# Gathering the visible keys of a block-sparse attention layer: 198 keys for each query tile in place of all keys up to its own block

## The edit

Each of the query tiles 1 to 3 gets a list of 198 keys: the 6 multiples of 64 below 384 (those that lie inside the window are masked off), the 64 keys before its block, and its own 128 keys. The first tile keeps its 128. The keys are copied into `kT` in this order, one list for each query tile, when they leave PSUM: seven copies in place of one. For the values, the 70 keys outside the own block ("far") are gathered from the latent `ck` as it leaves PSUM (`far_copy`, and the same for the low part on VectorE), and a new job `far` multiplies them with the value weights. Transposes, copies and products with V then take two parts, the own block and the far 70, and minima, exponentials and divisions are 198 wide. The mask shrinks to 512x198.

```diff
+        self.local = tag == "l1a"
+        self.width = (P, WIN, WIN, WIN) if self.local else tuple(P * c for c in chunks_by_tile)
+        self.parts = (1, 2, 2, 2) if self.local else chunks_by_tile
+NG_KEYS, HALFB = 6, 64
+FAR = NG_KEYS + HALFB
+WIN = FAR + P
...
+                    if is1 and s - PROJ0 - NT == 2:
+                        todo.append(("far", NG, 0))
...
+                def project_far(bn, ps):
+
+                    pe.wait_ge(ckl_done, bn + 1)
+                    for q in range(3):
+                        for m, (l, r) in enumerate(passes(farh, farl, wh, wl)):
+                            mm = pe.matmul(ps[0:FAR, q * P:(q + 1) * P], l[:, q, :],
+                                           r[:, o_kv + P:o_kv + 2 * P], start=(m == 0), stop=(m == 2))
+                    mm.then_inc(proj_done, 1)
...
-                    w = P * L.nkeys[qt]
+                    w = L.width[qt]
...
-                        mm = pe.matmul(out, q, kT[:, hg % 2, 0:w], start=True, stop=True)
+                        k0 = P + (qt - 1) * WIN if qt else 0
+                        mm = pe.matmul(out, q, kT[:, hg % 2, k0:k0 + w], start=True, stop=True)
...
-                    for c in range(L.nkeys[qt]):
-                        mm = pe.transpose(psT[m % 2][:, c * P:(c + 1) * P], prob[:, m % NP, c * P:(c + 1) * P],
-                                          R.ident[:])
+                    for c in range(L.parts[qt]):
+                        k0 = (FAR if qt and c == 0 else 0) if is1 else c * P
+                        mm = pe.transpose(psT[m % 2][:, c * P:(c + 1) * P], prob[:, m % NP, k0:k0 + P], R.ident[:])
...
+                            if is1 and c == 1:
+                                v, rows = VF[0:FAR, hg % VS, qt - 1, :], FAR
+                            else:
+                                v, rows = V[:, hg % VS, qt if is1 else c, v0:v0 + HD], P
                             mm = pe.matmul(psO[o][row:row + HD, qt * P:(qt + 1) * P],
-                                           V[:, hg % VS, c, v0:v0 + HD], PT[:, j, c * P:(c + 1) * P],
+                                           v, PT[0:rows, j, c * P:(c + 1) * P],
...
+                def far_copy(far, ps):
+
+                    act.activation(far[:, :, 0:NG_KEYS], ps[:, None, 0:NG_KEYS * HALFB:HALFB].to_broadcast(
+                        [P, 3, NG_KEYS]), ACT.Copy)
+                    act.activation(far[:, :, NG_KEYS:FAR],
+                                   ps[:, HALFB:HALFB + 3 * P].rearrange("p (q c) -> p q c", c=P)[:, :, 0:HALFB],
+                                   ACT.Copy)
+
+                def k_copy(slot, ps):
+
+                    act.activation(kT[:, slot, 0:P], ps[0:SW, 0:P], ACT.Copy)
+                    for q in range(3):
+                        w0 = P + q * WIN
+                        act.activation(kT[:, slot, w0:w0 + NG_KEYS], ps[0:SW, 0:NG_KEYS * HALFB:HALFB], ACT.Copy)
+                        op = act.activation(kT[:, slot, w0 + NG_KEYS:w0 + WIN],
+                                            ps[0:SW, q * P + HALFB:q * P + HALFB + HALFB + P], ACT.Copy)
+                    return op
...
+                    if is1:
+                        act.activation(VF[0:FAR, hg % VS], farv[0:FAR, :, c0:c0 + HD], ACT.Copy)
                     act.activation(V[:, hg % VS], rawv[:, :, c0:c0 + HD], ACT.Copy).then_inc(v_done, 1)
```

More of the change, by code:

```diff
@@ L307, in attention @@
         qT = S.sb("qT", [SW, 4, T], F32R)
-        kT = S.sb("kT", [SW, 4 if is0 else 2 * L.nks, T], F32R)
+        kT = S.sb("kT", [SW, 4 if is0 else 2 * L.nks, P + 3 * WIN if is1 else T], F32R)
         V = S.sb("V", [P, VS, NT, L.VW])
@@ L322, in attention @@
         if L.masked:
-            mask = S.sb("mask", [P, NT, T])
+            mask = S.sb("mask", [P, NT, L.width[-1]])
         beat = S.sb("beat", [P, NP])
@@ L338, in attention @@
             ckl = S.sb("ckl", [P, T], F32R)
+            farh = S.sb("farh", [P, 3, FAR], F32R)
+            farl = S.sb("farl", [P, 3, FAR], F32R)
+            farv = S.sb("farv", [P, 3, P])
+            VF = S.sb("VF", [P, VS, 3, L.VW])
             wmod = S.sb("wmod", [P, 2, NK, C])
@@ L383, in attention @@
         OUT_AT = (9, 10, 11, 20) if is0 else (12, 13, 14, 15)
-        NRAW = NT if is0 else NT + 2
+        NRAW = NT if is0 else NT + 3 if is1 else NT + 2
         NSMALL = 3 if is1 else 2
@@ L440, in attention @@
                  + ([("v", 0, 0), ("v", 0, 1)] + [("proj", 1, t) for t in range(NT)] if is0 else
-                    [("kv", 0, 0), ("kv", 0, 1)])
+                    [("kv", 0, 0), ("kv", 0, 1)] + ([("far", 0, 0)] if is1 else []))
                  + ([] if is0 else [("k", 0, i) for i in range(L.nks)]))
@@ L592, in run @@
                         freed[i] = [(raw_done, NRAW * bn + (NT + x + 1))]
+                    elif kind == "far":
+                        project_far(bn, psA[i])
+                        freed[i] = [(raw_done, NRAW * (bn + 1))]
                     elif kind == "k":
@@ L657, in weigh @@
                         pe.wait_ge(ol_done, b * NG * NO + u // NT * NO)
-                    nk = L.nkeys[qt]
+                    nk = L.parts[qt]
                     for c in range(nk):
@@ L754, in run @@
                         act.wait_ge(ck_mm, bn + 1)
+                        far_copy(farh, psA[i])
                         act.activation(ckh[:], psA[i][:], ACT.Copy).then_inc(ckh_done, 1)
@@ L764, in run @@
                         kv_copy(b, hg, x, psA[i], start)
+                    elif kind == "far":
+                        act.wait_ge(proj_done, NRAW * (b + (1 if hg == NG else 0)) + NRAW)
+                        act.activation(farv[0:FAR], psA[i][0:FAR, 0:3 * P].rearrange("p (q c) -> p q c", c=P),
+                                       ACT.Copy).then_inc(raw_done, 1)
                     elif kind == "k":
@@ L767, in run @@
                         act.wait_ge(kT_mm, L.nks * g + (x + 1))
-                        act.activation(kT[:, slot, :], psA[i][0:SW, :], ACT.Copy).then_inc(kT_done, 1)
+                        if is1:
+                            k_copy(slot, psA[i]).then_inc(kT_done, 1)
+                        else:
+                            act.activation(kT[:, slot, :], psA[i][0:SW, :], ACT.Copy).then_inc(kT_done, 1)
                     elif kind == "q":
@@ L773, in exps @@
                 def exps(b, n):
-                    w = P * L.nkeys[n // 4 % NT]
+                    w = L.width[n // 4 % NT]
                     act.wait_ge(min_done, b * NTILE + (n + 1))
@@ L782, in pT_copy @@
                     u, j = divmod(m, 4)
-                    w = P * L.nkeys[u % NT]
+                    w = P * L.parts[u % NT]
                     act.wait_ge(pT_mm, b * NTILE + (m + 1))
@@ L944, in rope_half @@
                     if i == 0:
-                        v.wait_ge(raw_done, NRAW * (b + hg // NG + 1))
+                        v.wait_ge(raw_done, NRAW * (b + hg // NG) + NT + 2)
                     x4, r4 = head_view(of_group(hg), 0, nh), head_view(rot, 0, nh)
@@ L1017, in run @@
                         v.wait_ge(ckh_done, bn + 1)
+                        far3 = psA[i][:, HALFB:HALFB + 3 * P].rearrange("p (q c) -> p q c", c=P)[:, :, 0:HALFB]
+                        glob = psA[i][:, None, 0:NG_KEYS * HALFB:HALFB].to_broadcast([P, 3, NG_KEYS])
+                        v.tensor_tensor(farl[:, :, 0:NG_KEYS], glob, f32(farh[:, :, 0:NG_KEYS]), ALU.subtract)
+                        v.tensor_tensor(farl[:, :, NG_KEYS:FAR], far3, f32(farh[:, :, NG_KEYS:FAR]), ALU.subtract)
                         v.tensor_tensor(ckl[:], psA[i][:], f32(ckh[:]), ALU.subtract).then_inc(ckl_done, 1)
@@ L1189, in batch @@
                         pool.wait_ge(rinv_done, b * U + (u + 1))
-                        w = P * L.nkeys[u % NT]
+                        w = L.width[u % NT]
                         for j in range(4):
@@ L2003, in layout @@
               | (n[None, :] // P > n[:, None] // P))
-    d["sparse_mask"] = np.where(hidden, np.float32(-1e30), np.float32(0.0))
+    seen = np.zeros((T, WIN), bool)
+    for q in range(NT):
+        rows, near = slice(q * P, (q + 1) * P), q * P - HALFB
+        if q == 0:
+            seen[rows, 0:P] = ~hidden[rows, 0:P]
+        else:
+            far = np.arange(NG_KEYS) * HALFB
+            seen[rows, 0:NG_KEYS] = ~hidden[rows][:, far] & (far < near)
+            seen[rows, NG_KEYS:WIN] = ~hidden[rows, near:near + HALFB + P]
+    d["sparse_mask"] = np.where(seen, np.float32(0.0), np.float32(-1e30))
     d["inv_freq"] = (1.0 / np.float32(10000.0) ** (np.arange(0, 64, 2, dtype=np.float32) / np.float32(64))
```

## What the kernel has to compute

```python
def _sparse_mask(T):
    idx = jnp.arange(T)
    blk = idx // 128
    future_block = blk[None, :] > blk[:, None]
    outside_window = jnp.abs(idx[None, :] - idx[:, None]) > 64
    global_visible = jnp.broadcast_to((idx % 64 == 0)[None, :], (T, T))
    return outside_window & ~global_visible | future_block

h = layernorm(x) * (1.0 + scale) + shift
q = h @ Wq.T                      # (4, 512, 16 heads, 32)
c_kv = h @ Wkd.T                  # (4, 512, 128)
k, v = c_kv @ Wku.T, c_kv @ Wvu.T # (4, 512, 4 heads, 32)
q, k = rope(q), rope(k)
scores = einsum(q, k) / sqrt(32)
scores = where(mask, -inf, scores)
y = einsum(softmax(scores), v)
return x + y @ Wo.T
```

## The kernel as it stood

| | before |
|---|---|
| time, median of 3 runs | 2983.79 us (2979.62 to 2985.05) |
| span of the profiled execution | 2973.1 us |
| PE (TensorE matmuls) busy | 2498.1 us, 84% |
| DVE (VectorE) busy | 1685.8 us, 57% |
| ACT (ScalarE) busy | 1242.6 us, 42% |
| POOL (GpSimd) busy | 945.5 us, 32% |
| first and last score product of the second layer (L626) | start at 1235.7 and 1685.4 us |
| `l1a_psT` transposes (L644) | x640, 134.5 us busy |
| `l1a_prob` minima (L1031) | x256, 122.1 us busy |
| `l1a_prob` exponentials (L777) | x256, 143.2 us busy |

### Profiler output for the unedited kernel

One profiled execution on the slowest core, in us unless ns is written; L12 is line 12 of the kernel. 1 busy time (PEld: TensorE's weight loads), 2 busy tenths in 40 slices (PEclk: granted clock), 3 DMA queues, 4 the chain that ended last, 5 costly groups with the idle time before them and its releaser, 6 DMA issues. The chain is left out here.

```text
span 2973.1 us, 49050 instructions
## 1 busy us (share of the span) xinstructions
PE 2498.1 (84%) x16368; PEld 2035.7 (68%) x16368; DVE 1685.8 (57%) x4627; ACT 1242.6 (42%) x2856; POOL 945.5 (32%) x982
## 2 busy tenths in 40 slices
PE   5879789788589999698788848889879999996787
PEld 4767677676478887576656537767668888885565
DVE  2777776677653443557675656576453333333866
ACT  1565565566421111556666636556441111112443
POOL 0233233243366666123233302233202112120422
PEclk8989899899799999678778969989989999997888
DMA  5000000000200100200000000000010010001000
GB/s 207 18 2 1 9 2 9 1 2 8 86 15 29 43 0 0 78 30 1 2 1 1 1 33 1 1 0 1 21 44 22 22 43 21 0 0 46 1 28 29
DMA packets 15747, 63.81 MB, mean 21 GB/s; under 512 B 2589, under 2 KB 2845, under 8 KB 10549
## 3 DMA queue, kind: packets, MB, share of 16 engines
q1 hardware_dynamic: 15540, 61.24, 5.7%
HBM read 57.00 MB, written 4.23 MB: 21 GB/s over the span
## 5 line engine op out<-in xcount | busy, mean ns | idle before, releaser
L777 ACT ACTIVATE l0a_prob<-l0a_prob,l0a_nmin 128x512 f32<-128x512 f32 x256 | 185.7, 726 | 199.8 <-DVE l0a_nmin L1031 199.6
L1553 POOL TENSOR_TENSOR l2m_hidl<-l2m_hid,l2m_hidh 128x512 fp32r<-128x512 f32 x64 | 100.8, 1575 | 482.5 <-DVE l2m_hidh L1529 482.5
L1195 POOL TENSOR_TENSOR l0a_prob<-l0a_prob,l0a_rinv 128x512 f32<-128x512 f32 x64 | 66.7, 1042 | 524.1 <-DVE l0a_rinv L1038 524.1
L1421 ACT ACTIVATE l2m_gate<-l2m_psG 128x512 f32<-128x512 f32 x64 | 38.3, 598 | 452.7 <-PE l2m_psU L1362 452.7
L1524 DVE TENSOR_TENSOR l2m_hid<-l2m_gate,l2m_psU 128x512 f32<-128x512 f32 x64 | 44.0, 688 | 300.1 <-ACT l2m_gate L1421 300.1
L777 ACT ACTIVATE l1a_prob<-l1a_prob,l1a_nmin 128x128 f32<-128x128 f32 (+3 forms) x256 | 143.2, 560 | 89.3 <-DVE l1a_nmin L1031 87.4
L644 PE MATMUL l0a_psT<-res_ident,l0a_prob 128*128 128x128 f32 x1024 | 167.0, 288 | 11.5 <-ACT l0a_PT L787 11.4
L1031 DVE CUSTOM_DVE_ANT_0 l0a_prob<-l0a_psS,l0a_mask 128x512 f32<-128x512 f32 x256 | 173.2, 687 | 2.6 <-issue 1.6
L1572 POOL TENSOR_TENSOR res_X<-res_X,l0m_share 128x512 f32<-128x512 f32 x128 | 162.3, 1295 | 26.2 <-DVE l0m_share L1513 25.0
L644 PE MATMUL l1a_psT<-res_ident,l1a_prob 128*128 128x128 f32 x640 | 134.5, 314 | 37.2 <-ACT l1a_PT L787 34.7
L1425 ACT ACTIVATE l0m_hid<-l0m_psG,l0m_b1c 128x512 f32<-128x512 f32 x64 | 44.2, 690 | 286.8 <-PE l0m_psG L1362 283.6
(11 more groups left out here) (374 smaller groups left out, 7859.7 us busy)
## 6 DMA issues: line engine op xcount, KB each, us to landing
l2m_stage<-in_l2m_w SPq DMA_DIRECT2D x8, 1536.0 KB, 6.9
l0m_stage<-in_l0m_w SPq DMA_DIRECT2D x8, 1024.0 KB, 4.8
cond_w<-in_wmod SPq DMA_DIRECT2D x6, 1024.0 KB, 5.9
res_X<-in_x SPq DMA_DIRECT2D x4, 1024.0 KB, 11.6
l0a_prob<-in_l0a_w SPq DMA_DIRECT2D x4, 1024.0 KB, 6.6
l1a_wmod<-in_wmod SPq DMA_DIRECT2D x4, 1024.0 KB, 5.3
out<-res_X SPq DMA_DIRECT2D x4, 1024.0 KB, 4.3
l_stage<-in_l_w SPq DMA_DIRECT2D x3, 1024.0 KB, 7.0
```

The source lines that it names most:

```text
L777: act.activation(prob[:, n % NP, 0:w], src[:, 0:w], ACT.Exp, bias=nmin[:, n % NP:n % NP + 1], scale=-1.0, accum_out=ssum[:, n % NP:n % NP ...
L1195: op = pool.tensor_tensor(x, x, r.to_broadcast([P, w]), ALU.mult)
L1553: pool.tensor_tensor(hidl[:, s % 2, m, :], hid[:, m, :], f32(hidh[:, s % 2, m, :]), ALU.subtract).then_inc(hl_done, 1)
```

## On the chip

New time over old: 0.9843, so faster.

The changed kernel took 2936.08 us (median of 4 runs, 2929.32 to 2936.59) against 2981.7 us before (4 runs, 2975.46 to 2985.05): a ratio of 0.9843, 95% interval 0.9826 to 0.986. The profiled execution of the changed kernel spans 2934.8 us, that of before 2973.1 us.

What follows compares the result with a forecast made beforehand. The prediction took TensorE to bound the second attention layer's steady part: some 78 us less busy time, taken at two thirds as 48 us, against 4 us for key copies, so 2983.8 - 48 + 4, about 2940 us, range 2908 to 2968.

Steps and rivals of the forecast that it cites:

- the first one: Second attention layer, steady part: TensorE bounds the kernel, busy 381.54 of 453 us, at a granted clock of 0.81.
- The busy time that was to go: Second layer, TensorE: transposes 40 us, products with V 16, score products 16 and perhaps 6, some 78 us.
- narrower score products: Second layer, TensorE: the last query tile's score products save 16 us, the third's perhaps 6 us.
- the added far products: Second layer, TensorE: 36 added products for the far values return about 5 us of busy time.
- The factor of two thirds: Second layer: busy time counts overlapping matmuls' ends, so two thirds of TensorE's saving is taken as true gain, 48 us.
- The narrower minima, exponentials and divisions: ScalarE and VectorE get back more than the key copies' 19 us in narrower exponentials, minima and copies; no separate gain.
- one term too large by some 24 us: Second layer, TensorE: 192 fewer transposes (40 us) and 30% fewer products with V (16 us), taken at two thirds.
- The key copies: ScalarE's seven copies for one add 19 us, issued ahead of need; 4 us charged where the groups meet.
- TensorE's wait for the copies out of PSUM: TensorE's wait for the transposed probabilities, 16.5 us in two batches, should shrink because the copies are narrower.
- The start: Start: nothing charged, since a smaller mask to load balances two more evacuations.
- The feared case: Key and far copies hold ScalarE's queue at each group's end, TensorE waits, 2995 us; chance of slower 0.05.

## Afterwards

### Why the time was right and its reason wrong

The number held: 2940 us was forecast (2908 to 2968), 44 us less than before, and 2936.08 was measured; the medians fell by 46 us, the layer that was changed by 39 us. The step that failed is the first one, that TensorE bounds the kernel where the change acts, so that its removed instructions would carry the gain.

**The main cause.** Most of the gain comes from narrower work off TensorE, and above all from VectorE's masked minima. With only the minima, exponentials and divisions cut to 198 columns, and TensorE's list left as it was, the layer fell from 528.2 to 491.3 us, and the kernel from 2979.35 to 2941.11 us; the full change brought the layer to 489.0 us. The minima alone gave 26.3 us of it (2976.52 to 2953.43 us), exponentials and divisions alone 16.3 us. VectorE's busy time between the first and last score product fell by 38 us with the minima alone and by 17 us with the others alone, and the kernel followed both. VectorE's relief in the second of these comes from GpSimd: an unchanged VectorE subtraction of 128x128 took 437 ns before and 331 ns with GpSimd's divisions narrower. How much of that kernel's gain went by this relief, and how much by the shorter exponentials and divisions themselves, no run separates. Nor does one separate VectorE's queue, the chain from minimum to exponential (ScalarE's wait for the minima fell from 86.8 to 67.8 us with the minima alone), and TensorE's clock, which rose to 0.87 in the same run.

**TensorE's busy share misled.** TensorE was busy 84% of the stretch (379 of 450 us), VectorE 68%. But the stretch alternates. In the view of the stages of the kernel before, 5 us each, the first figure after the length is TensorE's busy time, the third VectorE's, and the third from the end the granted clock:

```profile
1383.00:1388.00 5.00, 5.00 (x41) 4.04 (x40) 1.08 (x5) 2.51 (x7) 1.01 (x1) 1.00 0.02 3
1398.00:1403.00 5.00, 2.77 (x21) 1.52 (x21) 4.70 (x23) 3.58 (x13) 2.17 (x5) 1.00 0.01 3
...
1463.00:1468.00 5.00, 1.52 (x10) 0.78 (x13) 4.66 (x16) 3.17 (x11) 2.55 (x4) 0.81 0.00 0
1468.00:1473.00 5.00, 4.43 (x25) 3.16 (x26) 4.62 (x22) 3.45 (x11) 1.74 (x3) 0.50 0.00 0
```

In the output projection (the first row) TensorE is full and VectorE works 1.08 us. In the next two VectorE works 4.7 of 5 us and TensorE 2.8 or 1.5. In the last both look full, but TensorE runs at the lower of its two clock levels and gets through 25 instructions where the first row has 41. These are the clear cases: of the 89 slices of 5 us from 1235.7 us on, TensorE alone is at least 90% busy in 34, VectorE alone in 13, both in 7 and neither in 35. The average hid that VectorE's minima lie mostly outside the 41 slices that TensorE fills: 77 of their 120 us.

**TensorE's work was counted at a speed that it does not keep.** The busy time that was to go was put at 78 us (192 transposes at 211 ns, 30% of the products with V, narrower score products), 73 us with the added far products set against it; it fell by 35 us. Busy time times granted clock fell from 307 to 261 us. At the old clock of 0.81 the latter would be 322 us of busy time, 57 less than before (an estimate from these two figures): so the count itself was some 16 us too high, and the lower clock took another 21 us back. The granted clock fell from 0.81 to 0.76 as the work thinned: a transpose took 348 ns in place of 316, and a score product of 198 columns 418 ns, where the one of 256 columns had taken 382. In the run where TensorE kept its list and the other engines got faster, the clock rose to 0.88 and the same list took 354 us in place of 379. When the 192 transposes were put back into the changed kernel, the clock rose to 0.80, busy time stayed (344.5 against 343.5 us), and the time did not move (2931.63 us; 485.9 against 489.0 us for the layer). The Trainium skill, "TensorE: Matmul & The Clock Gate", in the section on the clock gate, says that the array is throttled by default and that activity releases the throttle. By that rule a thinner list runs slower and a denser one faster; the traces agree: 5.9, 6.3, 6.5 and 7.0 matrix instructions per us went with clocks of 0.76 (the changed kernel), 0.80 (with the transposes put back), 0.81 (before) and 0.88 (before, with the other engines' work narrower). The kernel with only fewer key blocks, 5.4 per us at 0.77, has wider score products than the changed one.

**The factor of two thirds, for overlap in the busy time, stood in for this.** It gave 48 us, of which 37 for the transposes and the products with V (two thirds of 56 us). Cut alone, with their copies, these gave 13.0 us of the layer (2979.35 to 2963.74 us), part of it by ScalarE's narrower copies. The narrower minima, exponentials and divisions, which the prediction used only to set against the new key copies, gave 36.9. That the sum came out at 44 is luck: one term too large by some 24 us, and one of 37 us left out.

**What held.** The key copies were priced at 4 us out of 19 added to ScalarE. With one copy in place of seven the layer was 5.8 us shorter, from the first to the last score product 4.2 us, and the ratios to the kernel before differ by 7 us, give or take some 8. So the copies do not cost their full 20 us; that it is 4 is not shown so closely. TensorE's wait for the copies out of PSUM shrank as said, from 16.5 us in two batches to 12.7 or 13.7, by where the cut is made. The start was to cost nothing and cost 2.2 us (34.2 to 36.4 us until the first score product; 32.9 to 34.2 us in the five kernels without the gathered far keys, 34.7 to 36.4 us in the three with them). The feared case, in which ScalarE's queue at each group's end takes the gain back to 2995 us, did not come.

**The parts do not simply add.** The narrower widths (36.9) and the fewer blocks (13.0), less the 5.8 of the key copies, make 44.1 us, and the full change gave 39.2. The cuts relieve the same stretches in part, and the far products, far copies and narrower score products are in no run by themselves; what each is worth stays open.

### What to carry to other kernels

Before pricing a change by the engine with the highest busy share, cut the stretch into slices of a few us and see which engine is full, and at which granted clock, in the slices where the change acts: here TensorE had 84% overall, and narrower minima on the engine with 68% gave 26 of the 39 us. Price TensorE's savings by busy time times granted clock and expect the clock to answer: here the clock fell when work was removed and rose when it was added, and the 192 added transposes cost nothing that could be seen. To know which engine carries a gain, cut the widths of one engine's instructions alone and leave the others' lists as they are.

### What the runs showed of the hardware

- GpSimd's work lengthens VectorE's instructions that stay within SBUF, and not those that read PSUM. With the divisions cut (156 to 120 us of GpSimd), an unchanged subtraction of 128x128 went from 437 to 331 ns and an unchanged product of 128x320 from 683 to 519 ns, while the 512-wide minimum from PSUM stayed at 685 and 686 ns. The Trainium skill, "SBUF — State Buffer", in the section "SBUF: two separate sides", describes a pair of ports that VectorE and GpSimd hold in turn, each for a whole instruction. The trace agrees. Before, the subtractions that ran beside a GpSimd instruction took 0.43 to 0.76 us (27 of 64) and all others 0.29. The one below starts while a division runs, and ends 0.15 us after it (1471.26 + 0.88 = 1472.14 us, 1471.53 + 0.76 = 1472.29 us). The longest of the products, 1293 ns against a median of 489 ns before, was 759 ns at most with the divisions cut.

```profile
1471.26 0.88 POOL L1195 TENSOR_TENSOR l1a_prob<-l1a_prob,l1a_rinv 128x384 f32<-128x384 f32 x1 [4.62 <-DVE l1a_rinv L1038]
```

```profile
1471.53 0.76 DVE L984 TENSOR_TENSOR l1a_stack<-l1a_raw,l1a_stack 128x128 fp32r<-128x128 f32 x1
```

```profile
L948 DVE TENSOR_TENSOR l1a_rot<-l1a_raw,l1a_sinS x32: 483/489/1293, 1228.9 to 1654.4; 128x320 f32<-128x320 f32 x32
```

```profile
L949 DVE TENSOR_TENSOR l1a_rot<-l1a_raw,l1a_sinS x32: 482/487/759, 1230.4 to 1642.7; 128x320 f32<-128x320 f32 x32
```

- 192 transposes of 128x128 added to a stretch of 407 us left TensorE's busy time where it was (344.5 against 343.5 us), with the granted clock at 0.80 in place of 0.76.
- Code that is the same in all kernels ended between 1198.7 and 1210.9 us after the start in the eight profiled executions, so a difference of a few us between two of them, taken over the whole kernel, says nothing. From its first to its last score product, the unchanged third layer took 350.4 to 351.2 us in all eight, the unchanged first layer 647.8 to 658.2 us.
